# Four-layer image kernel: statistics moved into the wavelet stage's tail, its second turning spread behind taps, and reordered mask steps in the masked convolution

## The diff under test

In the wavelet stage only the first 8 units are turned up front; units 8 and 9 are turned inside image 0's low-channel start, units 10 to 15 between the three-wide matmuls of image 0, and ScalarE copies one such unit out behind each of the first 8 scaled taps. VectorE does image 0's nine three-wide taps before its first low tap. Image 3 has 7 VectorE taps and 18 GpSimd taps in place of 5 and 20. The copies of image 3's three-wide result (two, from PSUM) stand behind all of its taps on ScalarE. The statistics of e1 (sums, means, centring, squares, variances) are made in this stage's tail, in 16 batches, while the last projection runs; e1 then only scales. In the masked convolution GpSimd makes the low part of the weights in place of VectorE, between its centring of groups 3 and 4; VectorE's steps to the first mask come earlier, its seventh sum later; the second half's largest values are taken before the batch loop, its mask is applied in batch 2 and spread in the middle of batch 3; ScalarE no longer waits for the zeroed margins.

```diff
-        HEAD_TAPS = 5
-        POOL_TAPS = K5 - HEAD_TAPS
+        HEAD_TAPS = (5, 5, 5, 7)
+        POOL_TAPS = tuple(K5 - n for n in HEAD_TAPS)
...
+        BATCHES = B * BANDS // 2
+        AHEAD = BATCHES - BANDS // 2
...
 # gpsimd, after the taps of all images
+            for j in range(BATCHES - 1):
+                if j < AHEAD:
+                    pool.wait_ge(mean_ready, j + 1)
+                else:
+                    pool.wait_ge(own_mean_ready, j + 1 - AHEAD)
+                pool.tensor_tensor(batch_of(normed, j, C), batch_of(k.X, j, C), spread(mean[:, j]), ALU.subtract)\
+                    .then_inc(centred_ready, 1)
...
 # scalar
+            for u in range(BANDS):
+                half_out(u)
+            act.wait_ge(const_in, 32)
...
-            act.wait_ge(half_ready, 2 * UNITS)
+            act.wait_ge(half_ready, 2 * BANDS)
...
+                    act.activation(square(scaled[:, at % 2, :]), window(b, 1, 5, HEAD_TAPS[b] + tap), ACT.Copy,
+                                   scale=weight(1, 5, HEAD_TAPS[b] + tap)).then_inc(scaled_ready, 1)
+                    if b == 0 and tap < BANDS:
+                        half_out(BANDS + tap)
...
+                    if b < B - 1 and tap in (last - 5, last - 2):
+                        conv_out((tap - last + 5) // 3)
+                if b == B - 1:
+                    conv_out(0)
+                    conv_out(1)
...
+            for j in range(AHEAD):
+                act.wait_ge(total_ready, j + 1)
+                act.activation(mean[:, j], total[:, j], ACT.Copy, scale=1.0 / C).then_inc(mean_ready, 1)
+            for j in range(BATCHES):
+                square_of(j)
...
 # tensor
+            def turn_between(b, h, tap):
+
+                after = {(0, 2): 10, (0, 4): 11, (0, 7): 12, (1, 0): 13, (1, 3): 14, (1, 6): 15}
+                if b == 0 and (h, tap) in after:
+                    turn_unit(after[h, tap])
...
 # vector
-            dve.wait_ge(half_ready, 2 * UNITS)
+            for n in range(K3):
+                three(0, n)
...
+            for j in range(AHEAD):
+                sum_of(j)
             for m in range(ADDS):
+                for j in range(3 * m, 3 * m + 3):
+                    square_sum(j)
                 add_product(B - 1, m)
+                sum_of(AHEAD + m)
+                own_mean(AHEAD + m)
+            dve.wait_ge(own_mean_ready, ADDS)
+            dve.tensor_tensor(batch_of(normed, BATCHES - 1, C), batch_of(k.X, BATCHES - 1, C), spread(mean[:, BATCHES - 1]),
+                              ALU.subtract).then_inc(last_centred, 1)
+            for j in range(AHEAD, BATCHES):
+                square_sum(j)
+            dve.wait_ge(square_sum_ready, BATCHES)
+            dve.tensor_scalar(next_var[:], next_var[:], 1.0 / C, None, ALU.mult).then_inc(var_ready, 1)
...
 # masked convolution, gpsimd
-            ln.gpsimd_centre(pool)
+            for g in range(4):
+                ln.centre_group(pool, g)
+            pool.wait_ge(weight_set, 2)
+            for i in range(2):
+                if i:
+                    pool.wait_ge(weight_low_set, 1)
+                pool.tensor_tensor(weight[half_rows(i), :, C:P], blocks[half_rows(i), :, half_rows(i)],
+                                   weight[half_rows(i), :, 0:C].bitcast(F32), ALU.subtract).then_inc(weight_low_set, 1)
+            pool.wait_ge(weight_low_set, 2)
+            for g in range(4, 8):
+                ln.centre_group(pool, g)
...
 # masked convolution, vector
             largest_of(0, 1)
+            ln.invert(dve, 0)
+            largest_scaled(0)
             ln.sum_group(dve, 4)
...
-            dve.wait_ge(weight_set, 2)
-            for i in range(2):
-                dve.tensor_tensor(weight[half_rows(i), :, C:P], blocks[half_rows(i), :, half_rows(i)],
-                                  weight[half_rows(i), :, 0:C].bitcast(F32), ALU.subtract).then_inc(weight_low_set, 1)
-            ln.invert(dve, 0)
-            largest_scaled(0)
+            take_by_tile(0)
             ln.sum_group(dve, 5)
-            take_by_tile(0)
+            make_mask(0)
             ln.sum_group(dve, 6)
-            make_mask(0)
-            ln.sum_group(dve, 7)
             apply_mask(0)
...
+                if g == 0:
+                    ln.sum_group(dve, 7)
...
             ln.add_eps(dve, 1)
+            largest_of(1, 0)
+            largest_of(1, 1)
+            ln.invert(dve, 1)
+            largest_scaled(1)
             for b in range(BATCHES):
                 for u in units_in(b):
                     low(u)
-                if b == 3:
+                if b == 1:
+                    take_by_tile(1)
+                if b == 2:
+                    make_mask(1)
                     apply_mask(1)
                 halves(b)
                 centre(b)
...
 # masked convolution, scalar
-            act.wait_ge(margins_set, 2 * B)
...
 # masked convolution, tensor
                 if b:
                     turn_back(2 * b - 1)
+                if b == 3:
+                    spread_mask(1)
...
-                if b == 3:
-                    spread_mask(1)
```

More of the change, by code:

```diff
@@ L967, in square, with through, batch_of, spread @@
             return pixels.rearrange("p (y x) -> p y x", y=HH)
+        def through(taps, b):
+            return sum(taps[:b])
+        def batch_of(buf, j, width):
+            b, m = j // (BANDS // 2), j % (BANDS // 2)
+            at = (b // 2 * BANDS + 2 * m) * 8 * width
+            return buf[:, at:at + 16 * width].rearrange("p (n i c) -> p n i c", i=2, c=width)[:, :, b % 2]
+        def spread(stat):
+            return stat.unsqueeze(2).to_broadcast([P, 8, C])
         @block.sync
@@ L983, in _ @@
                 acc = feats[:, b % 2, 2, 1, :]
-                for tap in range(POOL_TAPS):
+                for tap in range(POOL_TAPS[b]):
+                    at = through(POOL_TAPS, b) + tap
                     if tap == 0:
-                        pool.wait_ge(head_done, HEAD_TAPS * (b + 1))
+                        pool.wait_ge(head_done, through(HEAD_TAPS, b + 1))
                     else:
-                        pool.wait_ge(pool_done, POOL_TAPS * b + tap)
-                    pool.wait_ge(scaled_ready, POOL_TAPS * b + tap + 1)
-                    pool.tensor_tensor(acc, acc, scaled[:, tap % 2, :], ALU.add).then_inc(pool_done, 1)
+                        pool.wait_ge(pool_done, at)
+                    pool.wait_ge(scaled_ready, at + 1)
+                    pool.tensor_tensor(acc, acc, scaled[:, at % 2, :], ALU.add).then_inc(pool_done, 1)
@@ new lines, in half_out @@
+            def half_out(u):
+                act.wait_ge(turned_ready, u + 1)
+                g = u % BANDS
+                for i in range(2):
+                    rows = half[:, u // BANDS * 2 + i, :, 4 * g + 2:4 * g + 6, 2:2 + HH]
+                    act.activation(rows, product[:, u % 2, i * 2 * P:(i + 1) * 2 * P]
+                                   .rearrange("p (a y x) -> p a y x", a=2, y=4), ACT.Copy).then_inc(half_ready, 1)
+            for u in range(BANDS):
+                half_out(u)
@@ L1009, in _ @@
+            act.wait_ge(const_in, 32)
+            for n in range(K3 + PE_TAPS):
+                by = weight(0, 3, n) if n < K3 else weight(0, 5, n - K3)
+                act.activation(diag[:, n, :], k.ident[:], ACT.Copy, scale=by).then_inc(diag_ready, 1)
             act.wait_ge(half_zero, 4)
-            act.wait_ge(half_ready, 2 * UNITS)
+            act.wait_ge(half_ready, 2 * BANDS)
             for b in range(B):
@@ L1016, in conv_out @@
                         .then_inc(conv_read, 1)
[L1018 to L1025, removed]
+                if b == B // 2:
+                    act.wait_ge(half_ready, 2 * UNITS)
+                last = POOL_TAPS[b] - 1
+                for tap in range(POOL_TAPS[b]):
+                    at = through(POOL_TAPS, b) + tap
+                    if at >= 2:
+                        act.wait_ge(pool_done, at - 1)
+                    act.activation(square(scaled[:, at % 2, :]), window(b, 1, 5, HEAD_TAPS[b] + tap), ACT.Copy,
+                                   scale=weight(1, 5, HEAD_TAPS[b] + tap)).then_inc(scaled_ready, 1)
+                    if b == 0 and tap < BANDS:
+                        half_out(BANDS + tap)
+                    if tap in (9, 11):
+                        a = (tap - 9) // 2
                         if b >= 2:
@@ L1029, in _, with square_of, turn_unit @@
                                        scale=dw[:, a, 0:1]).then_inc(narrow_ready, 1)
-                    if tap in (14, 17):
-                        conv_out((tap - 14) // 3)
+                    if b < B - 1 and tap in (last - 5, last - 2):
[3 more added lines that the diff above has]
+                    conv_out(1)
+            def square_of(j):
+                if j < BATCHES - 1:
+                    act.wait_ge(centred_ready, j + 1)
+                else:
+                    act.wait_ge(last_centred, 1)
+                if j >= 2:
```

(57 more changed lines are left out.)

57 lines of the change are left out of this document (23 added, 34 removed).

## The computation

```python
x = x + _L1_conv_ref(_ln_c(x), w1, w3, w5, w_proj)       # wavelet stage
t = _to_tokens(x)
t = t + _L1_ffn_ref(_ln_t(t), gate_w, gate_b, w1, w2)    # expert choice, "e1"
x = _from_tokens(t, x)
x = x + _L2_conv_ref(_ln_c(x), weight, bias)             # masked convolution, "c"

# _L1_conv_ref: split into four half-resolution planes, then depthwise 1x1, 3x3, 5x5 and a projection
xd = concatenate([x[:, :, 0::2, 0::2], x[:, :, 0::2, 1::2], x[:, :, 1::2, 0::2], x[:, :, 1::2, 1::2]], axis=1)
feats = concatenate([_dwconv(xd, w1, 1), _dwconv(xd, w3, 3), _dwconv(xd, w5, 5)], axis=1)
y = einsum('bchw,oc->bohw', feats, w_proj[:, :, 0, 0])   # then interleaved back to full resolution

# _L2_conv_ref: a 32x32 tile whose largest |x| is not above 1e-6 is zeroed, then a 3x3 convolution
xb = abs(x).reshape(N, C, H // 32, 32, W // 32, 32)
active = xb.max(axis=(1, 3, 5)) > 1e-6
y = conv3x3(x * repeated(active), weight) + bias

# both normalisations (eps differs)
m = mean(v, channels); s = var(v, channels); (v - m) / sqrt(s + eps)
```

## Baseline

| | before |
|---|---|
| measured, median of 3 | 3547.93 us |
| profiled execution, own time | 3528.54 us |
| span of the profile | 3526.7 us |
| wavelet stage (GpSimd's first write to VectorE's last add to x) | 1607.86 to 1849.36 us |
| e1 stage (first sum to last add to x) | 1850.17 to 1930.93 us |
| masked convolution, first sum | 1932.30 us |
| GpSimd busy, 1780 to 1800 us | 19.37 of 20 us |
| TensorE busy, 1780 to 1800 us | 17.68 of 20 us |
| VectorE busy, 1780 to 1800 us | 20.00 of 20 us |

### Profiler output for the unedited kernel

One profiled execution on the slowest core, in us unless ns is written; L12 is line 12 of the kernel. 1 busy time (PEld: TensorE's weight loads), 2 busy tenths in 40 slices (PEclk: granted clock), 3 DMA queues, 4 the chain that ended last, 5 costly groups with the idle time before them and its releaser, 6 DMA issues. The chain is left out here.

```text
span 3526.7 us, 43940 instructions
## 1 busy us (share of the span) xinstructions
PE 2960.4 (84%) x16555; PEld 1929.7 (55%) x16555; DVE 2258.3 (64%) x3442; ACT 1209.1 (34%) x1770; POOL 1369.5 (39%) x1306
## 2 busy tenths in 40 slices
PE   6688888888888888886985585799999999999997
PEld 3377777777677777673654363244444444444445
DVE  4656666666666666666957776566666666666654
ACT  4011111111111111115534353555455455554445
POOL 1477777777777777765962201000000000000000
PEclk8888888888888878887997797699999999999999
DMA  4753333333333333320002011000000000000004
GB/s 125 162 136 105 105 104 105 105 104 105 104 104 105 105 104 104 105 87 10 0 1 63 0 36 25 1 1 1 1 1 1 1 1 1 1 1 1 1 1 105
DMA packets 147448, 196.07 MB, mean 56 GB/s; under 512 B 93540, under 2 KB 106822, under 8 KB 146823
## 3 DMA queue, kind: packets, MB, share of 16 engines
q0 software_dynamic: 55296, 151.07, 14.7%
q1 hardware_dynamic: 92039, 43.43, 5.2%
HBM read 172.90 MB, written 21.50 MB: 55 GB/s over the span
## 5 line engine op out<-in xcount | busy, mean ns | idle before, releaser
L668 POOL DMA_INDIRECT g_corners<-corner_table,g_index x1152 | 1094.5, 950 | 436.2 <-issue 350.6
L834 PE MATMUL g_turned<-ident,g_weighted 128*128 128x128 f32 (+1 forms) x5120 | 806.3, 330 | 153.1 <-DVE g_weighted L685 153.1
L834 PEld LDWEIGHTS g_turned<-ident,g_weighted 128*128 128x128 f32 (+1 forms) x5120 | 774.2, 233 | 220.6 <-DVE g_weighted L685 175.3
L2246 DVE TENSOR_REDUCE a_piece_max<-a_pieces 128x1 f32<-128x1024 f32 x492 | 602.1, 1224 | 359.1 <-PE a_pieces L2065 356.6
L2214 ACT ACTIVATE a_probs<-a_scores 128x1024 f32<-128x1024 f32 x512 | 503.3, 1020 | 581.0 <-PE a_scores L2141 580.4
L2097 PE MATMUL a_outs<-a_probs,a_value 128*64 128x512 f32 x2048 | 495.7, 605 | 0.0
L685 DVE TENSOR_TENSOR g_weighted<-g_corners,g_weight_now 128x2304 f32<-128x2304 f32 x128 | 327.0, 2554 | 259.0 <-DMA g_corners<-corner_table,g_index 249.6
L885 ACT ACTIVATE g_sample_t<-g_turned 128x512 f32<-128x512 f32 x128 | 76.4, 597 | 945.1 <-PE g_turned L834 945.1
L2051 POOL COPY a_value<-layer_normed 128x1008 f32<-128x1008 f32 x8 | 8.2, 1028 | 973.7 <-PE a_outs L2097 954.4
L2138 PE MATMUL a_scores<-a_query_hh,a_key 128*128 128x512 f32 x1024 | 318.0, 431 | 3.7 <-DVE a_query_hh L2257 1.9
L842 PE MATMUL g_product<-g_w_conv,g_sample_t 128*128 128x64 f32 (+1 forms) x1280 | 187.8, 284 | 107.7 <-ACT g_sample_t L887 107.7
(11 more groups left out here) (362 smaller groups left out, 3312.6 us busy)
## 6 DMA issues: line engine op xcount, KB each, us to landing
g_corners<-corner_table,g_index POOLq DMA_INDIRECT x1152, 2.7
corner_table<-deform_normed SPq DMA_DIRECT2D x256, 64.0 KB, 1.8
e_w<-in_L_ffn_weight_dram SPq DMA_DIRECT2D x3, 2080.0 KB
load_x<-in_x_dram SPq DMA_DIRECT2D x4, 1024.0 KB, 7.0
out_dram<-layer_normed SPq DMA_DIRECT2D x16, 256.0 KB, 2.1
e_sel<-in_sel_dram SPq DMA_DIRECT2D x3, 512.0 KB
w_proj<-in_proj_dram SPq DMA_DIRECT2D x1, 768.0 KB, 4.5
c_blocks<-in_conv_w_dram SPq DMA_DIRECT2D x1, 576.0 KB
```

The lines of the kernel that those rows point to most:

```text
L668: pool.indirect_dma_start(corners[r][:, t].rearrange("p k c -> p (k c)"), None, rows[s], bass.IndirectOffsetOnAxis(ap=index_now[r][:, t:t ...
L834: mm = pe.matmul(turned[0:part, h * P:(h + 1) * P], weighted[s % 2][:, n, at], k.ident[:], start=(n == 0), stop=(n == 3))
L2246: dve.tensor_reduce(piece_max[:, a, h:h + 1], banks.rearrange("p e q -> p (e q)"), AX_X, ALU.max, negate=True).then_inc(done, 1)
```

## Forecast, written ahead of the run

It took chains of latencies between barriers as the bound, with GpSimd's adds pacing the wavelet stage. Savings of 9 + 6 + 7 = 22 us, against a median of 3547.93 us, gave 3526 us, range 3508 to 3541.

## Timing with the edit

New time over old: 0.9944, so faster.

The changed kernel takes 3519.53 us (median of 8 runs, 3515.99 to 3527.20) against 3536.14 us (median of 8 runs of the kernel before, 3529.00 to 3548.12). The ratio is 0.9944, 95% interval 0.9930 to 0.9958: 16.6 us less by the medians, a saving of 0.56% (0.42 to 0.70%). The predicted 3526 us stood against the three runs that were known then, with a median of 3547.93 us.

What follows compares the result with a forecast made beforehand.

Steps and rivals of the forecast that it cites:

- e1: Stage between wavelet and masked convolution, not a run: needs only square root and inverse before scaling, near 1859 for 1867.57.
- GpSimd's adds as what sets the wavelet stage's pace: Wavelet stage: ten GpSimd adds take 24.30 us and set the pace; image 3 loses two, 4.9 us.
- The spread turning, with a last add 2 us later: Wavelet stage: units 10 to 15 wait for VectorE's first low tap, ninth tap near 1655, last add about 2 us later.
- The copies of image 3's three-wide result: Wavelet stage, image 3: moving these ScalarE copies behind all taps was given no time in the forecast.
- The last projection "follows as before": Wavelet stage's end: the last projection of 22.95 us follows GpSimd's last add unchanged.
- The statistics in the tail, 9 us net: Wavelet tail and e1: statistics under the last projection bring first scaling from 1867.57 to near 1859; 9 us net saved.
- Ahead of the first convolution, 6 us: Masked convolution: first scaling from 1957.14 to about 1953, ScalarE's first copy from 1965.10 to about 1959; 6 us saved.
- The mask's waits in the batches, 7 us: Masked convolution: TensorE's waits of 5.63 and 2.34 us go, less about 1 us; 7 us saved.
- The case for the other side: Wavelet stage: ScalarE's copies hold GpSimd some 15 us longer, VectorE's tail delays additions; about 3555 us; slower by over 0.5%: 0.05.

## Review

### Why the prediction was right, and where its terms were off

**The outcome and its main cause.** The change made the kernel faster, 16.6 us by the medians (ratio 0.9944, 0.9930 to 0.9958). The main cause is in the masked convolution, which has fewer waits of TensorE for VectorE's steps to the second mask. From its first sum to the first write of the stage behind it that stage fell from 165.87 to 153.92 us, and with its part of the change alone it took 153.50 us, though the timed kernel gained only 7 us (3 to 12) then. Most of this is the second half's mask steps: with only these put back, the 16 batches took 118.33 us in place of 108.93 us, and TensorE had idle times of 5.63, 1.51 and 2.34 us again, whose sum is the difference. The wavelet and e1 part gives 8.3 us in the pair of profiles and 5.4 us with that part alone. Inside it are two gains and two losses. The stretch from the last addition to x to e1's first scaling gave 11.0 us (18.21 to 7.24 us), and image 3 of the wavelet stage, from VectorE's first low tap to the last addition, 6.2 us (69.83 to 63.68 us). The stage's head took 7.5 us back (71.81 to 79.27 us up to image 1's first low tap), and the rest of e1 1.7 us (63.36 to 65.09 us).

The forecast was a saving of 22 us; it stood against 20.3 us in the stage lengths and 16.6 us in the medians. That the forecast time of 3526 us is close to 3519.53 us is partly luck: it was taken from a median of 3547.93 us of three runs, 11.8 us above that of eight, and the saving was put 5.4 us too high, and the two errors work against each other.

**GpSimd's adds as what sets the wavelet stage's pace: true at its head, not shown for the middle.** The forecast let these adds set the pace throughout. In the changed kernel VectorE's first low taps of images 1 and 2 stood 49.08 us apart and those of images 2 and 3 50.77 us. GpSimd was busy for 47.59 and 47.42 us there, but TensorE for 46.05 us at a granted clock of 1.00 and 47.77 us at 0.97, and the second distance grew by what TensorE's work grew. So TensorE, for whose results ScalarE's copies and VectorE's low taps stood for 3.23 and 5.00 us in the second of these stretches, bounded them at least as much as GpSimd. The number of GpSimd's taps was not changed in these images, so no term of the sum rests on this.

**The spread turning, with a last add 2 us later: right.** The forecast was that the last image's two fewer GpSimd taps (4.9 us) are lost again because units 10 to 15 are turned between matmuls that wait for VectorE, so that ScalarE stands until about 1638, the ninth tap comes out near 1655 and the last add ends 2 us later. ScalarE stood until 1640.10 us, GpSimd's ninth add began at 1655.60 us and its last ended at 1827.79 us, 2.4 us later than before. With those units turned ahead of the three-wide matmuls the stage took 233.12 us in place of 242.80 us and the kernel 3501.15 us; with all units turned first, as before, 234.00 us and 3510.80 us. The early start is thus worth only 0.9 us of stage when it works. Its place on TensorE cost 8.0 us by image 1's first low tap; the other 1.7 us of the difference are TensorE's clock. With all units turned first GpSimd's last add ended 211.04 us into the stage, for 217.56 us in the kernel before: the 4.9 us of two adds, and 1.3 us that stood before image 3 already.

**The copies of image 3's three-wide result: a term put at nothing.** The change moved them behind all taps on ScalarE, and the forecast gave this no time. With them back among the taps image 3 took 72.16 us for 63.68 us, since ScalarE stood for 8.29 and 2.58 us at the copies and GpSimd's adds with it. Of these 8.5 us 6.9 are in GpSimd's last add, the rest in the last projection. So the two fewer taps pay only together with this move.

**The last projection "follows as before": off by 2 us, to the good.** It took 20.96 us and not 22.95 us. Before, TensorE had idled for 6.85 us ahead of it, and the granted clock was 0.91 from GpSimd's last add to VectorE's last addition: 0.50, the 1.2 GHz level, from 1825.42 to 1829.60 us and 1.00, the 2.4 GHz level, from 1829.80 us on. After, it idled for 0.99 us and the clock was 1.00 throughout:

```profile
1825.42:1849.36 23.94, 22.95 (x96) 19.61 (x96) 2.75 (x4) 0.00 (x0) 0.01 (x1) 0.91 0.00 1
```

```profile
1827.79:1850.77 22.98, 21.25 (x97) 18.16 (x96) 18.16 (x30) 10.90 (x27) 15.13 (x16) 1.00 0.00 1
```

The first row is the kernel before, the second the changed one; the columns are the stretch, its length, the busy times of TensorE, its weight loads, VectorE, ScalarE and GpSimd, then the granted clock, the DMA share and GB/s. With the two copies back among the taps TensorE idled for 6.86 us again and the projection took 23.59 us. The Trainium skill, page "TensorE: Matmul & The Clock Gate", section "What's actually happening", says that the throttled state is the default and that activity releases it, between 1.2 and 2.4 GHz; the two rows agree. It also turned out that the projection is no longer started by GpSimd: it waited for the copy of the three-wide result at 1828.12 us, a dependence that the forecast did not name.

**The statistics in the tail, 9 us net: met, in part by luck.** The first scaling came at 1858.01 us (forecast near 1859) and the masked stage began 8.2 us earlier. But the 2.0 us of the projection that nobody forecast are in this, and so is the loss of 1.7 us in the rest of e1; they nearly cancel. With the wavelet and e1 part alone the same stretch gained 5.4 us, for the wavelet stage was 2.9 us longer there at the same instructions: 1.3 us of it up to image 1's first low tap, and 1.6 us up to that of image 2, where TensorE was busy for 47.67 us at a granted clock of 0.97 in place of 46.05 us at 1.00. The size of this term is known to 3 us, no better. The second half did gain a little more, as forecast: e1's last scaling ended at 1867.17 us for 1881.23 us. But at e1's end, 1923.10 us for 1930.93 us, only 7.8 us of these 14 were left. The turning and gating behind the scaling took 17.16 us for 14.19 us, and from the turning behind the exponentials to e1's end the stage took 38.77 us at a granted clock of 0.82 where it had taken 35.51 us at 0.92 before.

**Ahead of the first convolution, 6 us: the step that failed.** The forecast was that ScalarE's first copy of the turned tiles moves from 1965.10 to about 1959 us, as the mask comes earlier and ScalarE no longer waits for the zeroed margins. Half of it came: the stretch up to the first convolution matmul fell by 3.05 us (48.04 to 44.99 us). The first scaling did move as forecast, by 3.9 us. But ScalarE handles groups 4 to 7 first, and those go round a loop: a mean on ScalarE, GpSimd's centring of 1.90 us, the square of 1.06 us on ScalarE, and only behind it the next mean, 3.17 us in all. In the changed kernel GpSimd's last two centrings stood at 1947.76 and 1950.93 us, and the first copy (1953.83 us) followed the last square (1952.87 us) directly. In the kernel before the same loop ran from the first of these rows to the last:

```profile
1947.97 0.22 ACT L122 ACTIVATE c_mean<-c_total 128x16 f32<-128x16 f32 x1 [2.71 <-DVE c_total L105]
...
1959.85 2.70 POOL L114 TENSOR_TENSOR c_centred<-X,c_mean 128x1024 f32<-128x1024 f32 x1 [1.27 <-ACT c_mean L122]
...
1962.59 1.06 ACT L126 ACTIVATE layer_normed<-c_centred 128x1024 f32<-128x1024 f32 x1 [2.81 <-POOL c_centred L114]
```

The first copy had 1.46 us of idle time in front of it up to the margins, and no more than that could come from them. The rest is the last square, which stood 30.29 us behind the stage's first sum before and stands 28.80 us behind it now, 0.8 us of it by a last centring of 1.90 us in place of 2.70 us. The loop even began later: group 4's mean stood 15.67 us behind the first sum before and 16.98 us now, as VectorE takes the inverse and the scaled largest values ahead of that group's sum. Then it ran without a break: group 5's mean followed after 3.26 us, where it had followed after 5.25 us while VectorE still made the weights. The forecast counted the earlier mask and the margins as if nothing else stood in front of the copy.

**The mask's waits in the batches, 7 us: mis-sized by a wait that was left out.** It came to 8.9 us. The forecast had 5.63 and 2.34 us, less 1 us for the largest values ahead of the batches; it left out the 1.52 us for the maxima by tile. Of the sum of the three, 9.5 us, 0.6 us was lost, where the forecast had allowed 1 us. Nothing of it was lost ahead of the batches, where the stretch took 45.00 us with the largest values behind batch 0 and 44.99 us with them ahead.

**The case for the other side** was that ScalarE's copies hold GpSimd some 15 us longer than before and VectorE's crowded tail delays the last additions. GpSimd's idle times among its first nine taps sum to 14.5 us, 10.20 us of it at one place, but it had started 6 us earlier, and its ninth tap came 8 us later than before. In the tail VectorE stood idle for TensorE's product ahead of three of the four additions (0.72, 0.90 and 1.54 us), so its crowding delayed none of these three.

### What to carry to other kernels

Work that is slipped between two engines' instructions takes on every wait of the place where it is put. Look at what gates that place (here VectorE's fifteenth tap), and put the producer of a thing ahead of that gate even when its consumer is spread; it cost 8 us of one stage. The same holds for an engine's copies of another's result: two of them among ScalarE's taps cost the last image 8.5 us. When a wait is taken away, look for the next-latest event in front of the same instruction before its whole length is counted; here the wait was 1.46 us long and a loop of 3.17 us per group stood in front of it. Small steps of a serial decision that TensorE must take part in belong well ahead of the place where TensorE comes to them: here the largest values were taken before the loop of batches and the two other steps earlier inside it, and the waits of 5.6, 1.5 and 2.3 us went.

### What the runs showed of the hardware that was not expected

The same instructions took different times in different runs through TensorE's granted clock. The last stage took 82.20 us at a granted clock of 0.89 in the kernel before and 88.20 us at 0.84 in the changed one; of the other six kernels one had 82.4 us there at 0.89 (the one with units 10 to 15 turned ahead of the three-wide matmuls) and five had 87.0 to 88.1 us at 0.83 or 0.84. The windows of the kernel before and of the changed one, with the columns as above:

```profile
3444.50:3526.70 82.20, 58.81 (x823) 42.75 (x819) 42.70 (x64) 41.34 (x80) 1.10 (x3) 0.89 0.44 112
```

```profile
3426.00:3514.20 88.20, 64.57 (x823) 46.14 (x819) 42.78 (x64) 41.44 (x80) 1.09 (x3) 0.84 0.41 105
```

VectorE and ScalarE are busy for the same time within 0.1 us; only TensorE's busy time grew, by 5.8 us. The shorter time goes to the kernel before and to one that has nearly the whole change, so a difference of 6 us in one pair of spans can come from code that no change touched.

The clock also gave back what a longer stage had lost. With image 3's two copies put back among its taps the wavelet stage took 252.29 us, 9.5 us more than in the changed kernel, yet the rest of e1, with the same instructions, took 59.76 us, 5.3 us less, at a granted clock of 0.96 for 0.82 behind the exponentials. Why the clock rose there is not shown: e1's own instructions before that point did not differ. First that kernel, then the changed one:

```profile
1897.22:1931.35 34.13, 30.03 (x641) 23.56 (x641) 17.39 (x31) 9.50 (x16) 0.00 (x0) 0.96 0.01 3
```

```profile
1884.33:1923.10 38.77, 34.87 (x641) 26.43 (x641) 17.40 (x31) 9.49 (x16) 0.00 (x0) 0.82 0.01 2
```

The Trainium skill, page "TensorE: Matmul & The Clock Gate", section "What's actually happening", says that the same kernel shows different counts of matmuls at the lower clock from run to run. These profiles are of different kernels, but where the instructions are the same the granted clock differs as well (0.96 and 0.82, 0.89 and 0.84).
